# The soft experts' tail: row logits by transposing, mixing stacked in 96 rows, the residual carried by TensorE

## The chip, the cores and the metric

One Trainium2 chip, all 8 NeuronCores. Each core computes one batch element with all the weights; the cores do not exchange data. The metric is the device time in microseconds of the slowest core.

## The reference, cut to what matters

```python
h = concat([tokenizer(x, W), txt], axis=1)           # [640, 192] per batch element
h = h + attention(layernorm(h), ...)                 # unchanged, ends with fused @ Wo + bo
X = layernorm(h)                                     # then the soft experts, 32 slots (8 experts x 4)
Xn = X / (|X| + 1e-6);  sp = slot_params / (|slot_params| + 1e-6) * scale
logits = Xn @ sp                                     # [640, 32]
D = softmax(logits, over the 640 rows)               # dispatch
C = softmax(logits, over the 32 slots)               # combine
X_tilde = D.T @ Xn                                   # [32, 192], slot contents
H = gelu(X_tilde @ W_down + b_down)                  # per expert, 24 hidden each
Y_tilde = H @ W_up + b_up                            # [32, 192]
h = h + C @ Y_tilde                                  # [640, 192], the output
```

## The kernel before, in words

The 640 rows are five tiles of 128. The body, up to about 318 us, computes features, queries, attention and the fused projection in a software pipeline of slots `k`, each engine with its own queue written out by hand (the blocks at the end of the listing). The order of operations on an engine is the order of the calls there; engines wait for each other by semaphores (`wait_ge`, `then_inc`), and one engine's operations run strictly in that order.

The change lies in the tail, the class `SoftExperts`. Tiles 0 to 3 are part 0, tile 4, which the attention delivers last, is part 1. Its steps, with the line of the profile in brackets:

- `turn` [L1371] transposes normalised rows on TensorE, `store_turned` [L1453] moves them to SBUF on ScalarE (`xt`).
- `slot_logits` [L1382] multiplies slots by `xt`: logits with the 32 slots in the partitions, `lt`. `row_logits` [L1390] multiplies `xt` by slots: the same logits with rows in the partitions, `lc`. Both are fp32, two matmuls each (192 = 128 + 64 channels), and every fp32 matmul is two instructions in the trace.
- Dispatch softmax: `first_maximum`, `maximum` [L1310] on VectorE, `exp_dispatch` [L1458] on ScalarE with the sum read from its accumulator, `turn_dispatch` [L1397] back to rows, `dispatch` [L1333, L1335] the reciprocal of the sums and the move to SBUF.
- Combine softmax: `shift_combine` [L1317, L1318], `exp_combine` [L1463], `divide_combine` [L1325 to L1327], `turn_combine` [L1412], and the split in bfloat16 high and low parts by `high_combine` [L1472, ScalarE] and `low_combine` [L1341, VectorE].
- `gather` [L1405] makes the slot contents, moved by `first_of_contents` [L1476, ScalarE] and `rest_of_contents` [L1346, VectorE]; `down` [L1419, L1422], the gelu `hidden` [L1481], `turn_hidden` [L1427], `mask_hidden` [L1352], `up` [L1433, L1436], and the bfloat16 split of the outputs by `high_outputs` [L1485] and `low_outputs` [L1357].
- `mix` [L1445]: per tile three matmuls over 32 rows, high x high, high x low and low x high. `add_to_h` [L1363] adds to h in VectorE, in three groups (tiles 0 and 1, 2 and 3, 4), and `store` [L1491] issues one DMA for each from SyncE's queue.
- `warm_gelu` [L1467] is an activation of one element that makes ScalarE load the gelu table behind the exponentials. A table load shows as ACT_TABLE_LOAD under the line of the activation it precedes.
- `keep_warm` [L1595] issues matmuls of the identity with itself, whose result nobody reads, between steps: each is two instructions of 128 columns.

Around the tail's start, the attention's last tile goes through `normalize_y` [L1055, VectorE], `turn_y` [L871, TensorE], `fused_gelu` [L954, ScalarE], `low_y` [L1063], `project_out` [L887, L891], `add_to_h` [L1070]. `slot_logits(0)` is called in slot `FUSED`, the slot of the last fused projection, and `row_logits(0)` in slot `LAST_Y`, that of the last `turn_y`.

Of the kernel before, what the change touches and what calls it, by code (L numbers as in the profile page):

```python
# [1204 lines left out]
class SoftExperts:  # L1205
# [15 lines left out]
    DRAWN = ((0, 2), (2, 4), (4, TILES))  # L1221

    def __init__(self, nc, ex, rows, slots, ps, h, ident, att, out, sem):
# [10 lines left out]
        self.ct_hi, self.ct_lo = (slots.take(NTOK, dt=BF16)[self.SLOTS] for _ in range(2))  # L1234
        self.hr = slots.take(self.HALL)[self.SLOTS]
        self.yr_hi, self.yr_lo = (slots.take(DIM, dt=BF16)[self.SLOTS] for _ in range(2))
# [11 lines left out]
        names = ("pads chain aggr var roots norm turned xt_ready lt lc nmax exped rrec dturned dt_ready xtilde xd_first xd_rest "  # L1248
                 "cshift cexp cready cturned ct_hi_ready ct_lo_ready down hid hturned ht_ready up yr_hi_ready yr_lo_ready "
                 "mixed added out_done").split()  # L1250
# [62 lines left out]

    def shift_combine(self, dve, part):
# [16 lines left out]
    def dispatch(self, dve):  # L1331
        dve.wait_ge(self.s["exped"], 1)
        self.nc.vector.reciprocal(self.rs, self.rs).then_inc(self.s["rrec"], 1)  # L1333
        dve.wait_ge(self.s["dturned"], 1)
        self.nc.vector.tensor_copy(self.dt.rearrange("p t n -> p (t n)"), self.dturned_at).then_inc(self.s["dt_ready"], 1)  # L1335

    def low_combine(self, dve, part):
# [3 lines left out]
        self.nc.vector.tensor_tensor(self.ct_lo[:, cols], self.ct_at[part], self.ct_hi[:, cols],  # L1341
# [13 lines left out]
    def low_outputs(self, dve):  # L1355
        dve.wait_ge(self.s["yr_hi_ready"], 1)
        self.nc.vector.tensor_tensor(self.yr_lo, self.up_at, self.yr_hi, ALU.subtract).then_inc(self.s["yr_lo_ready"], 1)  # L1357

    def add_to_h(self, dve, n):
        first, stop = self.DRAWN[n]  # L1360
        dve.wait_ge(self.s["mixed"], n + 1)
        mixed = self.ps[:, n, 0:(stop - first) * DIM].rearrange("p (t d) -> p t d", d=DIM)
        self.nc.vector.tensor_tensor(self.h[:, first:stop, :], mixed, self.h[:, first:stop, :], ALU.add).then_inc(self.s["added"], 1)  # L1363
# [137 lines left out]
def early_fusion_kernel(nc, a, out):  # L1501

    with ExitStack() as ctx:
# [64 lines left out]
        with nc.Block() as block:  # L1568
# [21 lines left out]
            def _(pe):  # L1590
# [42 lines left out]
                for k in range(slot_at(kv.STEPS), att.SLOTS.stop):  # L1633
# [5 lines left out]
                    if k == LAST_Y:  # L1639
                        experts.row_logits(pe, 0)  # L1640
# [286 lines left out]
```

## Time and profile before

| | |
|---|---|
| three runs | 350.14, 350.9, 393.31 us; median 350.9 |
| the profiled execution | 350.0 us |
| its span on the slowest core | 348.3 us (the eight: 345.7 to 348.3) |
| mean granted TensorE clock by core | 0.980 to 0.994 of full |
| TensorE busy, share of the span | 94% |
| VectorE, ScalarE, GpSimd | 76%, 77%, 53% |

Times of rows are microseconds from the start of the span of their core. A granted clock of 1.00 is TensorE's full clock, 2.4 GHz, and 0.50 its lower level, 1.2 GHz. The end of a matmul is modelled, and a group of matmuls includes the last one's tail; where the next operation starts tells more of how long TensorE was held. "PEld" rows are weight loads, which overlap matmuls.

### The profile page before, as it was taken

Reading aid. Unit: us, or ns where it says so; the run is one execution under the profiler, and the core shown is the slowest. Engines: PE = TensorE matmul, PEld = TensorE weight load, DVE = VectorE, ACT = ScalarE, POOL = GpSimd, SP = SyncE. Lnnn points to the kernel's source line nnn. Section 1 sums busy time; section 2 is a strip of 40 time slices with the busy share of each in tenths; the row PEclk is TensorE's granted clock in tenths of the full one; section 3 lists DMA queues with packets and bytes.
Section 4 is the critical chain, followed back from the end, with each engine's and each line's share of the span. In section 5 each row is a group of like instructions: output and inputs, shape, how many; then the busy total and the mean of one; then the engine's idle time right before and its main releaser. Section 6 shows DMA issues by size and latency. Waiting matters only on the chain.

```text
span 348.3 us, 7544 instructions; the slowest of 8 cores (345.7 to 348.3 us)
## 1 busy us (share of the span) xinstructions
PE 328.1 (94%) x2769; PEld 233.9 (67%) x2769; DVE 265.2 (76%) x549; ACT 267.3 (77%) x454; POOL 185.6 (53%) x188
## 2 busy tenths in 40 slices
PE   0898999999999999998999999999999999899996
PEld 0775886687778776665667666676676666564864
DVE  2799979978869897899968788687977788544432
ACT  4999999959479988988798888979888887701340
POOL 4000400026999998999876657565666666400000
PEclk9999999999999999999999999999999999999895
DMA  7999989759100122212221213122132124220001
GB/s 176 313 308 355 320 224 308 260 143 283 53 0 3 26 45 47 47 24 48 48 42 28 47 31 62 26 45 47 24 48 39 36 42 58 35 47 0 0 2 56
DMA packets 41012, 32.61 MB, mean 94 GB/s; under 512 B 34128, under 2 KB 35344, under 8 KB 40720
## 3 DMA queue, kind: packets, MB, share of 16 engines
q1 hardware_dynamic: 40976, 32.14, 35.1%
q8 instruction: 22, 0.36, 0.6%
q14 instruction: 14, 0.11, 0.2%
HBM read 23.77 MB, written 0.49 MB: 70 GB/s over the span
## 4 chain that ended last, share of the span: by engine, by line
PE 80%; issue 6%; DVE 6%; ACT 4%; DMA 1%; POOL 1%; POOLq 0%; SPq 0%; DVEq 0%; ACTq 0%
PE banks L853 33%; PE banks L248 10%; PE banks L816 3%; PE banks L524 3%; PE banks L420 3%; PE banks L260 3%; PE banks L833 2%; PE banks L834 2%; PE banks L835 2%; PE banks L802 2%; PE banks L805 2%; PE banks L803 2%; PE banks L806 2%; PE banks L804 2%; ACT sources L938 2%
## 5 line engine op out<-in xcount | busy, mean ns | idle before, releaser
L853 PE MATMUL banks<-large,sources 128*128 128x384 bf16 x720 | 128.6, 331 | 1.8 <-DVE sources L1042 1.8
L938 ACT ACTIVATE sources<-banks,fixed 64x384 f32<-64x384 f32 x160 | 106.6, 666 | 19.4 <-PE banks L816 17.2
L853 PEld LDWEIGHTS banks<-large,sources 128*128 128x128 bf16 x720 | 66.6, 96 | 50.2 <-issue 2.0
L1118 POOL TENSOR_TENSOR sources<-sources 128x384 bf16<-128x384 f32 x80 | 68.4, 861 | 39.4 <-ACT sources L938 38.9
L1111 POOL TENSOR_TENSOR heads<-heads,fixed 128x6 f32<-128x6 f32 x40 | 58.9, 1471 | 8.8 <-DVE heads L1003 8.8
L248 PE MATMUL banks<-large 128*128 128x384 bf16 (+1 forms) x252 | 45.5, 336 | 11.3 <-ACT large L179 10.8
L248 PEld LDWEIGHTS banks<-large 128*128 128x128 bf16 (+1 forms) x252 | 30.5, 131 | 23.5 <-issue 12.6
L662 POOL TENSOR_TENSOR large<-large 128x768 bf16<-128x768 f32 (+1 forms) x26 | 39.9, 1548 | 3.9 <-DVE fixed L341 3.9
L1003 DVE TENSOR_REDUCE heads<-heads 128x6 f32<-128x390 f32 x40 | 22.3, 557 | 24.4 <-ACT heads L925 24.2
L317 POOL TENSOR_TENSOR fixed<-fixed 128x2 f32<-128x2 f32 (+1 forms) x3 | 1.6, 517 | 65.6 <-DVE fixed L332 65.6
L1009 DVE TENSOR_TENSOR heads<-heads 128x384 f32<-128x384 f32 x40 | 30.5, 762 | 0.0
L1031 DVE TENSOR_TENSOR sources<-sources 128x384 bf16<-128x384 f32 x40 | 22.9, 572 | 8.4 <-ACT sources L948 8.3
L217 DVE TENSOR_TENSOR large<-large 128x1536 bf16<-128x1536 f32 x15 | 26.2, 1748 | 2.5 <-ACT large L180 2.4
L925 ACT ACTIVATE heads<-heads 128x384 f32<-128x384 f32 x40 | 21.0, 526 | 8.4 <-DVE heads L989 7.2
L833 PE MATMUL banks<-fixed,sources 128*128 128x65 bf16 x240 | 26.1, 193 | 1.1 <-POOL sources L1118 1.0
L989 DVE SCALAR_TENSOR_TENSOR heads<-heads 128x384 f32<-128x384 f32 x40 | 26.4, 661 | 0.0
L834 PE MATMUL banks<-fixed,sources 128*128 128x65 bf16 x240 | 26.2, 193 | 0.0
L835 PE MATMUL banks<-fixed,sources 128*128 128x65 bf16 x240 | 26.1, 193 | 0.0
L948 ACT ACTIVATE sources<-sources 128x384 bf16<-128x384 f32 x40 | 20.8, 519 | 5.6 <-DVE sources L1023 5.6
L833 PEld LDWEIGHTS banks<-fixed,sources 128*128 128x128 bf16 x240 | 22.4, 98 | 3.8 <-POOL sources L1118 1.2
L834 PEld LDWEIGHTS banks<-fixed,sources 128*128 128x128 bf16 x240 | 22.1, 98 | 2.3
L1023 DVE TENSOR_TENSOR sources<-banks,heads 128x384 f32<-128x384 f32 x40 | 22.3, 558 | 1.4
(172 smaller groups left out, 636.7 us busy)
## 6 DMA issues: line engine op xcount, KB each, us to landing
large<-in_wf SPq DMA_DIRECT2D x24, 384.0 KB, 8.8
large<-in_tok_w SPq DMA_DIRECT2D x9, 576.0 KB, 13.1
sources<-in_wq_t SPq DMA_DIRECT2D x1, 3072.0 KB, 27.8
large<-in_x SPq DMA_DIRECT2D x6, 384.0 KB, 12.9
kv_weights<-in_kv_w SPq DMA_DIRECT2D x1, 1536.0 KB, 23.8
sources<-sources SPq DMA_TRANSPOSE x40, 2.8
large<-in_wo SPq DMA_DIRECT2D x1, 576.0 KB, 13.6
fixed<-in_bf SPq DMA_DIRECT2D x1, 384.0 KB, 16.0
```

Of the source, the lines that this page charges most:

```text
L217: self.nc.vector.tensor_tensor(self.low[:, m % self.LOWS], self.feat[:, n % self.FEATS], self.high(n), ALU.subtract).then_inc(self.lows, 1)
L248: last = self.nc.tensor.matmul(out, lhs, rhs, start=i == 0 and c == 0 and k == 0, stop=whole and ends and k == self.SLOTS - 1, skip_group_ ...
L662: self.nc.gpsimd.tensor_tensor(lo, words, hi, ALU.subtract).then_inc(self.pool_lo, 1)
L833: mm(out, ph, self.kv.hi[:, hd, :], start=n == 0, stop=False, skip_group_check=True)
L834: mm(out, ph, self.kv.lo[:, hd, :], start=False, stop=False, skip_group_check=True)
L835: last = mm(out, pl, self.kv.hi[:, hd, :], start=False, stop=n == self.SIX - 1, skip_group_check=True)
L853: last = self.nc.tensor.matmul(self.ps_y[:, half, 0:self.HC], lhs, rhs[:, c, half * self.HC:(half + 1) * self.HC], start=c == 0 and n == 0 ...
L938: last = self.nc.scalar.activation(self.phi[sign * DH:(sign + 1) * DH, k % 2, :, head, :], self.turned_at(k)[rows, 0:self.PAIRS * P].rearr ...
L989: self.nc.vector.scalar_tensor_tensor(out=q, in0=self.total[:, k % 2].unsqueeze(2).broadcast_to([P, self.SIX, DH]), scalar=1.0 / DH, in1=q ...
L1009: self.nc.vector.tensor_tensor(self.z[:, k % 2], self.q[:, k % self.QRING], self.ssq[:, k % self.SQRING].unsqueeze(2).broadcast_to([P, sel ...
L1111: self.nc.gpsimd.tensor_tensor(var, var, self.rows.half[:, 0:self.SIX], ALU.pow).then_inc(self.s["q_rstd"], 1)
L1118: self.nc.gpsimd.tensor_tensor(self.phi_lo[:, k % 2, :, head], self.phi[:, k % 2, :, head], self.phi_hi[:, k % 2, :, head], ALU.subtract). ...
```

## The change

- `row_logits` no longer multiplies. `slot_logits`' result is copied to SBUF (`move_logits` on ScalarE for part 0, `move_last_logits` on VectorE for part 1) and transposed, one instruction per tile.
- `slot_logits(0)` moves behind the last `turn_y`; four keep-warm matmuls stand in its old place. `row_logits(0)` moves behind the last projection, `row_logits(1)` behind `gather`; `turn_combine(0)` ahead of `turn_dispatch`, with three keep-warm matmuls between.
- The combine weights and slot outputs are stacked in 96 partitions: weights (high, high again, low), outputs (high, low, high again). The copies "again" are made by ScalarE (`again_combine`, `high_outputs`). `mix` is then one matmul per tile.
- `carry` multiplies h by the identity (fp32) into the banks of the mix, which accumulates on it; five such matmuls take the places of keep-warm ones. The additions become copies, `move_to_h` on VectorE for the first and third group and `move_to_h_too` on ScalarE for the second.
- ScalarE's and VectorE's orders in the tail are rewritten, as the last part of the diff shows.

```diff
     def dispatch(self, dve):
-        dve.wait_ge(self.s["exped"], 1)
-        self.nc.vector.reciprocal(self.rs, self.rs).then_inc(self.s["rrec"], 1)
         dve.wait_ge(self.s["dturned"], 1)
         self.nc.vector.tensor_copy(self.dt.rearrange("p t n -> p (t n)"), self.dturned_at).then_inc(self.s["dt_ready"], 1)
+        self.nc.vector.reciprocal(self.rs, self.rs).then_inc(self.s["rrec"], 1)
...
+    def move_last_logits(self, dve):
+        cols = slice(self.PARTS[1][0] * P, NTOK)
+        dve.wait_ge(self.s["exped"], 1)
+        self.nc.vector.tensor_copy(self.lt_sb[:, cols], self.lt[:, cols]).then_inc(self.s["lt_moved"], 1)
...
     def row_logits(self, pe, part):
         first, stop = self.PARTS[part]
-        sl = self.ex['sl']
+        pe.wait_ge(self.s["lt_moved"], part + 1)
         for t in range(first, stop):
-            for k, rows in self.CHUNKS:
-                last = self.nc.tensor.matmul(self.lc[part][:, t - first, :], self.xt[rows, k, t * P:(t + 1) * P], sl[rows, k, :],
-                                             start=k == 0, stop=k == 1)
+            last = self.nc.tensor.transpose(self.lc[part][:, t - first, :], self.lt_sb[:, t * P:(t + 1) * P],
+                                            self.ident[self.SLOTS, self.SLOTS])
         last.then_inc(self.s["lc"], 1)
...
     def mix(self, pe):
...
         for n, (first, stop) in enumerate(self.DRAWN):
             for t in range(first, stop):
-                out, cols = self.ps[:, n, (t - first) * DIM:(t - first + 1) * DIM], slice(t * P, (t + 1) * P)
-                for i, (lhs, rhs) in enumerate(((self.ct_hi, self.yr_hi), (self.ct_hi, self.yr_lo), (self.ct_lo, self.yr_hi))):
-                    last = self.nc.tensor.matmul(out, lhs[:, cols], rhs, start=i == 0, stop=i == 2)
+                last = self.nc.tensor.matmul(self.mixed_at(n)[:, t - first], self.ct[stack, t * P:(t + 1) * P], self.yr[stack],
+                                             start=False, stop=t == stop - 1, skip_group_check=True)
             last.then_inc(self.s["mixed"], 1)
+
+    def carry(self, pe, tiles):
+        for t in tiles:
+            n = next(n for n, (first, stop) in enumerate(self.DRAWN) if first <= t < stop)
+            first = self.DRAWN[n][0]
+            self.nc.tensor.matmul(self.mixed_at(n)[:, t - first], self.ident, self.h[:, t, :], start=t == first, stop=False,
+                                  skip_group_check=True)
...
+    def move_logits(self, act):
+        cols = slice(0, self.PARTS[0][1] * P)
+        act.wait_ge(self.s["lt"], 1)
+        self.nc.scalar.activation(self.lt_sb[:, cols], self.lt[:, cols], ACT.Copy).then_inc(self.s["lt_moved"], 1)
...
+    def again_combine(self, act, part):
+        first, stop = self.PARTS[part]
+        cols = slice(first * P, stop * P)
+        act.wait_ge(self.s["ct_hi_ready"], part + 1)
+        self.nc.scalar.activation(self.ct[self.STACK[1], cols], self.ct[self.STACK[0], cols],
+                                  ACT.Copy).then_inc(self.s["ct_again"], 1)
...
                     if k == FUSED:
                         experts.turn(pe, 0)
+                        keep_warm(SPARE_LOGITS, 4)
+                    if k == LAST_Y:
                         experts.slot_logits(pe, 0)
-                    if k == LAST_Y:
-                        experts.row_logits(pe, 0)
-                keep_warm(SPARE_FUSED, 10)
+                keep_warm(SPARE_FUSED, 1)
+                experts.row_logits(pe, 0)
+                keep_warm(SPARE_FUSED, 9)
                 experts.turn(pe, 1)
+                keep_warm(SPARE_FUSED, 1)
                 experts.slot_logits(pe, 1)
+                experts.turn_combine(pe, 0)
+                keep_warm(SPARE_CONTENTS, 3)
+                experts.turn_dispatch(pe)
+                keep_warm(SPARE_CONTENTS, 1)
+                experts.gather(pe)
                 experts.row_logits(pe, 1)
-                experts.turn_combine(pe, 0)
-                keep_warm(SPARE_CONTENTS, 4)
-                experts.turn_dispatch(pe)
-                keep_warm(SPARE_LOGITS, 1)
-                experts.gather(pe)
+                experts.down(pe)
+                experts.carry(pe, range(0, 1))
                 experts.turn_combine(pe, 1)
-                experts.down(pe)
-                keep_warm(SPARE_LOGITS, 1)
+                experts.carry(pe, range(1, 2))
                 experts.turn_hidden(pe)
-                keep_warm(SPARE_LOGITS, 1)
+                experts.carry(pe, range(2, 3))
                 experts.up(pe)
-                keep_warm(SPARE_LOGITS, 2)
+                experts.carry(pe, range(3, TILES))
                 experts.mix(pe)
...
+                experts.move_logits(act)
                 experts.exp_combine(act, 0)
                 experts.store_turned(act, 2)
                 experts.exp_dispatch(act)
+                experts.high_combine(act, 0)
                 experts.exp_combine(act, 1)
                 experts.warm_gelu(act)
-                experts.high_combine(act, 0)
                 experts.first_of_contents(act)
+                experts.hidden(act)
                 experts.high_combine(act, 1)
-                experts.hidden(act)
+                experts.again_combine(act, 0)
+                experts.again_combine(act, 1)
                 experts.high_outputs(act)
+                experts.move_to_h_too(act, 1)
...
-                    if k == att.SLOTS.stop - 1:
-                        experts.shift_combine(dve, 0)
-                    if k == LAST_Y:
-                        experts.first_maximum(dve)
...
+                experts.shift_combine(dve, 0)
+                experts.normalize(dve, 2)
+                experts.first_maximum(dve)
                 experts.divide_combine(dve, 0)
-                experts.normalize(dve, 2)
                 experts.maximum(dve)
+                experts.move_last_logits(dve)
+                experts.dispatch(dve)
                 experts.shift_combine(dve, 1)
-                experts.dispatch(dve)
+                experts.rest_of_contents(dve)
                 experts.divide_combine(dve, 1)
-                experts.rest_of_contents(dve)
                 experts.low_combine(dve, 0)
+                experts.mask_hidden(dve)
                 experts.low_combine(dve, 1)
-                experts.mask_hidden(dve)
                 experts.low_outputs(dve)
-                for n in range(len(experts.DRAWN)):
-                    experts.add_to_h(dve, n)
+                experts.move_to_h(dve, 0)
+                experts.move_to_h(dve, 2)
```

## Rows read from the trace of the kernel before

**Rows 1.** Spans and clocks by core: us from first to last instruction, mean granted TensorE clock.
```profile
core 0: 346.0 us, clock 0.991
...
core 5: 347.9 us, clock 0.984
...
core 7: 348.3 us, clock 0.980
```

**Rows 2.** Chain that ended last, slowest core: start us, us, what.
```profile
308.44 9.20 PE banks L853 x54
```

**Rows 3.** Busy time by stretch, core 5; busy (x) PE PEld DVE ACT POOL, PEclk, DMA, GB/s.
```profile
325.00:329.00 4.00, 4.00 (x40) 3.96 (x40) 2.73 (x11) 1.42 (x2) 0.62 (x1) 1.00 0.00 0
...
335.00:337.00 2.00, 1.73 (x21) 1.49 (x20) 0.53 (x3) 0.55 (x3) 0.00 (x0) 0.99 0.00 0
...
339.00:341.00 2.00, 2.00 (x8) 1.08 (x7) 0.28 (x2) 0.00 (x0) 0.00 (x0) 0.50 0.00 0
```

**Rows 4.** Busy time by stretch, core 0, the same columns.
```profile
325.00:329.00 4.00, 4.00 (x28) 3.83 (x28) 2.10 (x8) 1.55 (x2) 0.00 (x0) 0.66 0.00 0
...
339.00:341.00 2.00, 1.92 (x12) 1.35 (x12) 0.35 (x3) 0.34 (x2) 0.00 (x0) 1.00 0.00 0
```

**Rows 5.** Timeline, core 5, ahead of the last projection: start us, us, engine, line, operation.
```profile
320.07 2.02 PE L1382 MATMUL banks<-kv_weights,ex_sl 128*32 128x512 f32 x4 [0.74 <-ACT kv_weights L1453]
...
320.83 0.68 DVE L1055 TENSOR_SCALAR sources<-sources,heads 128x768 f32<-128x768 f32 x1 [0.94 <-POOL heads L1126]
...
322.02 0.88 PE L871 MATMUL banks<-ident,sources 128*128 128x128 f32 x6
...
322.74 2.66 PE L1390 MATMUL banks<-ex_sl,kv_weights 128*128 128x32 f32 x16
...
325.33 0.69 PE L887 MATMUL banks<-large,sources 128*128 128x192 bf16 x6
...
326.89 2.42 PE L1595 MATMUL banks<-ident 128*128 128x128 f32 x20
```

**Rows 6.** Timeline, core 5, from the last tile's logits to the contents.
```profile
332.31 0.19 DVE L1317 TENSOR_REDUCE kv_weights<-banks 128x1 f32<-128x32 f32 x1 [0.16 <-PE banks L1390]
...
332.88 0.18 ACT L1458 ACTIVATION_READ_ACCUMULATOR large<-banks,large 32x1 f32 x1
...
332.97 0.21 ACT L1463 ACTIVATE kv_weights<-kv_weights 128x32 f32<-128x32 f32 x1
...
333.20 1.28 ACT L1467 ACT_TABLE_LOAD   x1
...
333.63 0.49 PE L1397 MATMUL banks<-ident,large 32*128 32x32 f32 x5
...
336.48 0.20 ACT L1476 ACTIVATE kv_weights<-banks 128x32 f32<-128x32 f32 x1 [1.31 <-PE banks L1405]
```

**Rows 7.** Timeline, core 5, from `down` to the stores.
```profile
336.82 0.70 PE L1419 MATMUL banks<-ex_wd,kv_weights 128*32 128x192 f32 x2 [0.27 <-ACT kv_weights L1476]
...
338.09 0.80 PE L1595 MATMUL banks<-ident 128*128 128x128 f32 x2
...
338.82 0.36 PE L1427 MATMUL banks<-ident,large 32*128 32x32 f32 x2
...
341.26 1.22 PE L1595 MATMUL banks<-ident 128*128 128x128 f32 x4
...
342.42 2.58 PE L1445 MATMUL banks<-large 32*128 32x192 bf16 x15
...
343.59 0.56 DVE L1363 TENSOR_TENSOR h<-banks,h 128x384 f32<-128x384 f32 x1 [1.52 <-PE banks L1445]
...
344.17 1.85 SPq L1491 DMA_DIRECT2D out<-h  x3
...
344.55 0.84 DVE L1363 TENSOR_TENSOR h<-banks,h 128x384 f32<-128x384 f32 x2 [0.40 <-PE banks L1445]
```

**Rows 8.** Timeline, core 0, `down`.
```profile
337.70 0.48 PE L1419 MATMUL banks<-ex_wd,kv_weights 128*32 128x192 f32 x2 [0.27 <-ACT kv_weights L1476]
```

More of the change, by code:

```diff
@@ L1221 @@
     DRAWN = ((0, 2), (2, 4), (4, TILES))
+    MIXED = (0, 1, 4)
+    STACK = tuple(slice(n * NP_, (n + 1) * NP_) for n in range(3))
     def __init__(self, nc, ex, rows, slots, ps, h, ident, att, out, sem):
@@ L1233, in __init__ @@
         self.ed = slots.take(NTOK)[self.SLOTS]
-        self.ct_hi, self.ct_lo = (slots.take(NTOK, dt=BF16)[self.SLOTS] for _ in range(2))
-        self.hr = slots.take(self.HALL)[self.SLOTS]
-        self.yr_hi, self.yr_lo = (slots.take(DIM, dt=BF16)[self.SLOTS] for _ in range(2))
+        self.ct, self.yr = slots.take(NTOK, dt=BF16), slots.take(DIM, dt=BF16)
+        self.hr, self.lt_sb = slots.take(self.HALL)[self.SLOTS], slots.take(NTOK)[self.SLOTS]
         self.top, self.nmax, self.rs, self.warm = slots.take(2)[self.SLOTS], *(slots.take(1)[self.SLOTS] for _ in range(3))
@@ L1247, in __init__ @@
         self.ht_at = [ps[:, 7, 256:256 + NP_], ps[0:self.REST, 7, 256 + NP_:256 + 2 * NP_]]
[L1248 to L1250 removed]
+        names = ("pads chain aggr var roots norm turned xt_ready lt lt_moved lc nmax exped rrec dturned dt_ready xtilde xd_first xd_rest "
+                 "cshift cexp cready cturned ct_hi_ready ct_again ct_lo_ready down hid hturned ht_ready up yr_hi_ready yr_again yr_lo_ready "
+                 "mixed moved_by_vector moved_by_scalar out_done").split()
         self.s = {n: sem("ff_" + n) for n in names}
@@ L1471, in high_combine @@
         act.wait_ge(self.s["cturned"], part + 1)
-        self.nc.scalar.activation(self.ct_hi[:, first * P:stop * P], self.ct_at[part], ACT.Copy).then_inc(self.s["ct_hi_ready"], 1)
+        self.nc.scalar.activation(self.ct[self.STACK[0], first * P:stop * P], self.ct_at[part],
+                                  ACT.Copy).then_inc(self.s["ct_hi_ready"], 1)
+    def again_combine(self, act, part):
[4 more added lines that the diff above has]
+                                  ACT.Copy).then_inc(self.s["ct_again"], 1)
     def first_of_contents(self, act):
@@ L1484, in high_outputs, with move_to_h_too @@
         act.wait_ge(self.s["up"], 1)
-        self.nc.scalar.activation(self.yr_hi, self.up_at, ACT.Copy).then_inc(self.s["yr_hi_ready"], 1)
+        self.nc.scalar.activation(self.yr[self.STACK[0]], self.up_at, ACT.Copy).then_inc(self.s["yr_hi_ready"], 1)
+        act.wait_ge(self.s["yr_hi_ready"], 1)
+        self.nc.scalar.activation(self.yr[self.STACK[2]], self.yr[self.STACK[0]], ACT.Copy).then_inc(self.s["yr_again"], 1)
+    def move_to_h_too(self, act, n):
+        act.wait_ge(self.s["mixed"], n + 1)
+        self.nc.scalar.activation(self.h[:, slice(*self.DRAWN[n]), :], self.mixed_at(n), ACT.Copy).then_inc(
+            self.s["moved_by_scalar"], 1)
     def store(self, sp):
-        for n, (first, stop) in enumerate(self.DRAWN):
-            sp.wait_ge(self.s["added"], n + 1)
+        moved = (("moved_by_vector", 1), ("moved_by_scalar", 1), ("moved_by_vector", 2))
+        for (first, stop), (name, count) in zip(self.DRAWN, moved):
+            sp.wait_ge(self.s[name], count)
             sp.dma_start(self.out[first:stop].rearrange("t p d -> p t d"), self.h[:, first:stop, :]).then_inc(self.s["out_done"], 16)
```

18 lines of the change are left out of this document (11 added, 7 removed).

## The prediction, made before the changed kernel was seen

> **What bounds the kernel now.** Read the spans of the cores first [rows 1]: the eight end within 2.6 us of each other, and the time is the slowest one's, 348.3 us of span in an execution that took 350.0 us, so 1.7 us lie around the span. Then the chain that ended last [rows 2]: up to about 318 us it is the fused projection's run of matmuls, the body, which the change leaves alone. Behind it comes a tail of some 30 us in which the last tile's output projection, the soft experts and the stores follow each other, one engine handing to the next, with nothing large beside them. Every microsecond on that chain counts in full; everything else in the tail is free. So the change is priced as a new chain of handovers, not by busy shares.
>
> The granted clock by stretches comes next, since it decides what TensorE's part of the tail costs. On core 5 it is at its full level (2.4 GHz) from 325 to 337 us and at half (1.2 GHz) from there on, in spite of keep-warm matmuls [rows 3]; on core 0 it is mostly at half around 325 to 329 and full at the end [rows 4]. Core 5 then needs 11.1 us from `down` to its end (336.82 to 347.9), core 0 8.3 us (337.70 to 346.0) [rows 1, 7, 8]. I sum on core 5: it lost nothing in front and all of it behind, which is the case I expect of the latest core after the change.
>
> **The change part by part.**
>
> *Front: what stands before the last projection.* Before, `slot_logits` of the first four tiles runs ahead of the last `turn_y`. The normalised y is ready at 320.83 + 0.68 = 321.51, but `turn_y` begins only at 322.02 [rows 5], because those four long passes hold TensorE; behind `turn_y`, `row_logits` takes 322.74 to 325.33, and the projection begins when it is through. Now four keep-warm matmuls stand in the old place. They are 8 passes of about 0.11 us (twenty took 2.42 with the last one's tail, at 326.89), through before 321.51, so `turn_y` starts 0.46 us earlier; `slot_logits`, 1.95 us from its start to the next operation (320.07 to 322.02), takes the place of 2.59 us of `row_logits`. Gain 0.46 + 0.64 = **1.1 us**. Next in line would be y's gelus, which end with `turn_y` 0.46 us earlier and are not late. `row_logits` of these tiles is now four transposes behind the projection with one keep-warm matmul fewer beside them; VectorE has its statistics to do meanwhile, so they are hidden, unless the clock is at half there (then up to 0.5 us). ScalarE's copy of the logits falls behind the gelus, ahead of the exp table load, which was idle time. The moved `shift_combine(0)` (two short operations) fits into GpSimd's root, `first_maximum` and `divide_combine(0)` into the time in which the last tile is turned, copied and multiplied; by my count VectorE is free 0.2 us before `maximum` needs it. Nothing.
>
> *Up to the gather.* The dispatch exponential is ready at 332.88 + 0.18 = 333.06, but `turn_dispatch` starts at 333.63 [rows 6], behind `row_logits(1)`, `turn_combine(0)` and four keep-warm matmuls. The change takes `row_logits(1)` and one of the four away: `turn_dispatch` then waits for the exponential alone. Gain **0.5 us**. VectorE has one more copy here (32x128), done while the transposes run; the reciprocal moves behind the copy that the gather waits for.
>
> *From the gather to `down`: a wait takes the place of those removed.* `row_logits(1)` now stands behind `gather` on TensorE, and it starts this sequence: transpose, VectorE's `shift_combine(1)`, ScalarE's `exp_combine(1)`, then `warm_gelu` with its table load, and only then, on the same queue, `first_of_contents`, for which `down` waits. Before, the table load ran at 333.20, over a microsecond ahead of need; `first_of_contents` began at 336.48, straight behind the gather, and `down` at 336.82 [rows 6, 7]. Now the queue holds it back by: transpose 0.1; maximum and subtraction, 0.19 each with their gaps 0.45; exponential 0.21; table load 1.28; `warm_gelu` and gaps 0.15. That is **+2.2 us**, and TensorE stands idle for all but 0.1 of it. The bounds are 2.0 and 2.4. It hits because ScalarE works its queue in order.
>
> A rule to weigh here. In [rows 6] the load starts 0.02 us after the activation ahead of it ends (332.97 + 0.21 = 333.18, load at 333.20), and lasts 1.28 us. The Trainium skill, "ScalarE: Activation LUTs", section "What ACT_TABLE_LOAD costs", states 1283 ns for the load, as here, and a drain of about 1380 ns beside it. By that rule the switch would cost 1.4 us more.
>
> *From `down` to the mix: carrying h by TensorE.* The five tiles of h now go through TensorE as fp32 matmuls with the identity, two passes of 192 columns each, in the place of keep-warm pairs of 128 columns. The nearest price: four keep-warm passes at the half clock take 341.26 to 342.42 = 1.16 us [rows 7]. A pass of 128 columns is 0.11 at the full clock, so 0.21 at half; four are 0.85, which leaves 0.3 for the changeover to the next operation. One carried tile is then 0.65 + 0.3. Between `down` and `turn_hidden` there was one keep-warm pair, 338.09 to 338.82 = 0.73 us, about what the gelu needs; now there are two carries and a transpose, 0.95 + 0.25 + 0.95 = 2.15, so +1.4 (without changeovers +0.8). Ahead of `up` one carry for one pair: +0.2 (0). Ahead of the mix two carries for four passes, +0.4 (0.1). Sum **+1.9 us** at the half clock, bounds 0.9 and 2.0; at the full one everything halves and the waits of the other engines cover most of it: about +0.5. ScalarE's copies of the combine weights and of the outputs into the stack lie beside this; the last is as long as VectorE's `low_outputs`, which already stands there.
>
> *The mix and the end.* Fifteen matmuls become five, each over 96 rows. Core 5 starts at 342.42; VectorE's first addition begins after six matmuls at 343.59, the second after twelve at 344.55 [rows 7]: 0.16 us a matmul and 0.37 behind the last. With five, the three groups are complete at 0.53, 0.85 and 1.01 us. VectorE's first copy, taken at the 0.56 of the addition, ends at 1.09, and ScalarE's beside it at about 1.4. The stores then follow each other on SyncE, 0.41 us of issue each: 1.12, 1.53, 1.94. From the third issue (about 345.6) to the span's end were 2.3 us. New end: 1.94 + 2.3 = 4.2 us after the mix starts, against 347.9 - 342.42 = 5.5. Gain **1.2 us** (at the full clock about 0.5): most of the ten saved matmuls, but the queue of stores is next.
>
> **The sum** on core 5: 347.9 - 1.1 - 0.5 + 2.2 + 1.9 - 1.2 = 349.2 us of span, against 348.3 for the slowest before; with 1.7 around it 350.9. The profiled execution lay 0.1 to 0.9 below the two close runs of the three (350.14 and 350.9), so I add 0.3: **351.2 us**. For core 0 the same terms give 346.0 + 1.3, plus about 2.5 for an end now at half, less what its front no longer loses, about 349.
>
> **The rivals.**
> - *Slower: the clock is at half in front too.* Cores 0 and 5 differ in 325 to 329 by 0.66 against 1.00 of granted clock [rows 3, 4]. TensorE now waits about 1.2 us ahead of `turn_y`. If the latest core falls there, its projection (18 matmuls, 1.56 us at the full clock, 325.33 to 326.89 [rows 5]) takes up to 1.5 us more, and the ten keep-warm matmuls and four transposes end after the last tile is ready: +0.5 to +1. It decides for slower than before from 0.5 us of loss on. Against it: dense 512-column passes now stand just ahead of the projection, where 16 passes of 32 columns stood when core 0 fell. Time 352.9 us. The Trainium skill, "TensorE: Matmul & The Clock Gate", section "Part 4: PE-mode transpose", states that transposes don't count as work for the clock in the way matmuls do; by that rule the edit from `row_logits` to transposes speaks for this rival. No row here separates the two kinds.
> - *Faster: the clock is full again before the mix.* The carries are full 128x128 matmuls and leave no gap. Core 0 shows what the end is worth at the full clock: 8.3 against 11.1 us. With the smaller carry price and the smaller gain at the mix that is 2 to 3 us less: 348.7. Against it: core 5 stayed at half with TensorE at 2.00 of 2.00 us busy [rows 3], and there now is an idle stretch of over 2 us just ahead.
> - *A longer switch.* The gelu load may hold the queue longer when the next operation is ready behind it: before, only the tiny `warm_gelu` followed, and nobody waited for it. Held for as long again as the load's own 1.28 us, the time is 352.5. Against it: `exp_combine`'s own switch in front and this one show 1.28 us and no more [rows 6]. The drain stated above would be this rival.
> - *The table load isn't where I put it.* If it lands ahead of `exp_combine(1)`'s wait, or the switch overlaps it, 1.3 us come back: 349.9. Against: the exponential needs the other table.
>
> **How the numbers follow.** The forecast has 0.5 (350.4 to 352.2 by the bounds of its terms and a start of the tail that differs by several tenths between cores), the half clock in front 0.15, the full clock at the end 0.23, the longer switch 0.05, the load elsewhere 0.07. The range takes in all but the outer parts of the two clock cases: 348.5 to 353.0. Two per cent, about what a measurement of this kernel can tell from no change, are 7 us; none of these cases moves it so far. Same 0.97, 0.015 on either side.
>
> **What would show it.** The last projection starts about 1.1 us earlier against the end of the body; `turn_dispatch` starts with the exponential's end; the gelu table load lies between the gather and `first_of_contents`, which waits over 2 us with TensorE idle; `turn_hidden` waits for TensorE's own queue rather than for the gelu; two store issues stand back to back. If TensorE's clock is full from `down` on in the slowest core, or at half in 325 to 329, the prediction errs by the amounts above.

## The result, and the profile after

Twelve runs of the changed kernel had a median of 351.47 us, twelve of the kernel before beside them 350.61. The ratio is 1.0028, interval 1.0018 to 1.0038: about 1.0 us slower, which is "same" by the measure of two per cent, as forecast. A few executions fell into a slow state in which the cores of a die show a lower clock (397.07 us; 393.31 and 369.2 before), so the medians are of all runs, and the ratios here and below leave those runs out. The forecast was 351.2, from a sum that put the change at 0.9 us over the slowest span before.

The eight spans after are 348.0 to 349.6 us; these are three of them, to stand against [rows 1]:

```profile
core 5: 348.9 us, clock 0.982
core 6: 349.6 us, clock 0.983
core 7: 348.0 us, clock 0.987
```

The span is measured here from the first `turn` of the experts (318.30 before, 317.83 after, core 5), which takes out when the body ended. Core 5 divides so, in us:

| stretch, by TensorE's starts | before | after | difference | predicted |
|---|---|---|---|---|
| first `turn` to last projection | 7.03 | 6.03 | -1.00 | -1.1 |
| to `turn_dispatch` | 8.30 | 7.79 | -0.51 | -0.5 |
| to `gather` | 0.92 | 0.91 | 0 | 0 |
| to `down` | 2.27 | 4.51 | +2.24 | +2.2 |
| to `mix` | 5.60 | 7.28 | +1.68 | +1.9 |
| to the end of the span | 5.48 | 4.55 | -0.93 | -1.2 |
| whole tail | 29.60 | 31.07 | +1.47 | +1.3 |

The front, core 5's timeline, answering [rows 5]:

```profile
321.10 0.87 PE L871 MATMUL banks<-ident,sources 128*128 128x128 f32 x6 [1.34 <-DVE sources L1055]
...
321.90 2.02 PE L1389 MATMUL banks<-kv_weights,ex_sl 128*32 128x512 f32 x4
...
323.86 0.69 PE L887 MATMUL banks<-large,sources 128*128 128x192 bf16 x6
...
325.76 0.43 PE L1397 MATMUL banks<-ident,large 32*128 32x32 f32 x4
...
326.12 2.27 PE L1633 MATMUL banks<-ident 128*128 128x128 f32 x18
```

`turn_y` no longer stands behind `slot_logits`; the projection begins when `slot_logits` is through, as before it began behind `row_logits`. The row logits of four tiles, 2.59 us ahead of the projection before, are 0.36 us behind it (325.76 to 326.12).

From the dispatch exponential to `down`, answering [rows 6]:

```profile
331.41 0.18 ACT L1480 ACTIVATION_READ_ACCUMULATOR large<-banks,large 32x1 f32 x1
...
331.65 0.49 PE L1404 MATMUL banks<-ident,large 32*128 32x32 f32 x5 [0.30 <-ACT large L1480]
...
332.56 1.89 PE L1412 MATMUL banks<-kv_weights 128*128 128x32 f32 x20
...
334.38 0.24 PE L1397 MATMUL banks<-ident,large 32*128 32x32 f32 x1
...
334.88 0.19 DVE L1324 TENSOR_TENSOR kv_weights<-banks,kv_weights 128x32 f32<-128x32 f32 x1
...
335.11 0.23 ACT L1485 ACTIVATE kv_weights<-kv_weights 128x32 f32<-128x32 f32 x1 [3.04 <-DVE kv_weights L1324]
335.36 1.28 ACT L1489 ACT_TABLE_LOAD   x1
...
336.65 0.20 ACT L1489 ACTIVATE large<-large 32x1 f32<-32x1 f32 x1
336.76 0.17 ACT L1506 ACTIVATE kv_weights<-banks 128x32 f32<-128x32 f32 x1
...
337.07 0.82 PE L1426 MATMUL banks<-ex_wd,kv_weights 128*32 128x192 f32 x2 [2.45 <-ACT kv_weights L1506]
```

`turn_dispatch` starts 0.06 us after the accumulator is read. Then read downwards from the gather: transpose, subtraction, exponential, table load, warm-up, contents, `down`, each starting within some hundredths or a tenth of a microsecond of the one above. The gather's matmuls ended at 334.45; `first_of_contents` started at 336.76.

From `down` to the stores, answering [rows 7]:

```profile
338.46 1.01 PE L1462 MATMUL banks<-h,ident 128*128 128x192 f32 x2
...
339.26 0.42 PE L1419 MATMUL banks<-ident,kv_weights 128*32 128x128 f32 x1
...
339.48 0.85 PE L1462 MATMUL banks<-h,ident 128*128 128x192 f32 x2
...
340.26 0.36 PE L1434 MATMUL banks<-ident,large 32*128 32x32 f32 x2
...
340.55 1.01 PE L1462 MATMUL banks<-h,ident 128*128 128x192 f32 x2
...
341.49 0.85 PE L1440 MATMUL banks<-ex_wu,kv_weights 128*32 128x192 f32 x2
...
342.91 1.65 PE L1462 MATMUL banks<-h,ident 128*128 128x192 f32 x4
...
344.35 1.01 PE L1453 MATMUL banks<-large 96*128 96x192 bf16 x5
...
344.92 0.84 DVE L1370 COPY h<-banks 128x384 f32<-128x384 f32 x2 [1.20 <-PE banks L1453]
345.24 0.49 ACT L1521 ACTIVATE h<-banks 128x384 f32<-128x384 f32 x1 [1.51 <-PE banks L1453]
345.50 1.45 SPq L1529 DMA_DIRECT2D out<-h  x3
```

`turn_hidden` starts at 340.26, 1.22 us after its input (the gelu runs from 338.63 to 339.04): TensorE's own queue, two carries and a transpose, holds it. The three groups of the mix are ready within half a microsecond, but SyncE issues its three stores one after the other.

The clock, core 5, answering [rows 3]; in 335 to 337 TensorE has no matmul at all:

```profile
325.00:329.00 4.00, 3.91 (x35) 3.51 (x33) 2.88 (x12) 1.20 (x3) 0.70 (x1) 1.00 0.00 0
...
333.00:335.00 2.00, 1.62 (x19) 1.47 (x18) 0.31 (x3) 0.00 (x0) 0.00 (x0) 1.00 0.00 0
335.00:337.00 2.00, 0.00 (x0) 0.00 (x0) 1.39 (x6) 1.79 (x4) 0.00 (x0) 0.75 0.00 0
...
339.00:341.00 2.00, 2.00 (x8) 1.33 (x7) 0.31 (x3) 1.14 (x4) 0.00 (x0) 0.50 0.00 0
```

At 339 to 341 all eight cores are at half, of which three were full before; cores 0, 4 and 7 come back to full between 341 and 345, the others not before their last matmul. In front it is the other way round: at 321 to 329 all eight are full, where five of eight had fallen. So the change moved the loss from one place to the other. Core 7, the slowest before, had lost in both: it took 16.85 us from the first `turn` to `turn_dispatch`, where core 5 took 15.33. This is why the longest tail of the eight grew by only 0.3 us (30.84 to 31.16) while core 5's grew by 1.47.

### The profile page after: what moved, and what is told of

Same layout as the page of the kernel before. It is cut to its first block, busy times and chain, and to the rows that moved or that the text cites. A ratio compares the mean times of both kernels' runs of the same rounds, so it can differ in the third digit from the quotient of the medians.

```text
span 349.6 us, 7520 instructions; the slowest of 8 cores (348.0 to 349.6 us)
## 1 busy us (share of the span) xinstructions
PE 326.0 (93%) x2754; PEld 232.0 (66%) x2754; DVE 265.0 (76%) x549; ACT 269.9 (77%) x459; POOL 185.7 (53%) x188
## 4 chain that ended last, share of the span: by engine, by line
PE 80%; DVE 6%; issue 5%; ACT 5%; DMA 1%; POOL 1%; POOLq 0%; SPq 0%; DVEq 0%; ACTq 0%
PE banks L853 33%; PE banks L248 10%; PE banks L816 3%; PE banks L524 3%; PE banks L420 3%; PE banks L260 3%; PE banks L833 2%; PE banks L834 2%; PE banks L835 2%; PE banks L802 2%; PE banks L805 2%; PE banks L803 2%; PE banks L806 2%; PE banks L804 2%; ACT sources L938 2%
## 5 line engine op out<-in xcount | busy, mean ns | idle before, releaser
L248 PE MATMUL banks<-large 128*128 128x384 bf16 (+1 forms) x252 | 46.5, 341 | 11.6 <-ACT large L179 11.3
L248 PEld LDWEIGHTS banks<-large 128*128 128x128 bf16 (+1 forms) x252 | 31.7, 135 | 23.3 <-issue 13.0
L197 DVE SCALAR_TENSOR_TENSOR large<-large 128x768 f32<-128x768 f32 x18 | 18.2, 1017 | 7.6 <-ACT large L171 6.6
```

The lines of the kernel that those rows point to most:

```text
L248: last = self.nc.tensor.matmul(out, lhs, rhs, start=i == 0 and c == 0 and k == 0, stop=whole and ends and k == self.SLOTS - 1, skip_group_ ...
```

## The experiments

Each ran beside the kernel before on its own chip, so times are compared by the ratio. None of the ratios is as much as two per cent from 1; what is told apart here are tenths of a per cent, by the intervals and by the stretches of the profiles. "Tail" is the longest of the eight from first `turn` to end, "full" the number of cores whose stretches from `down` to `mix` have the length of the full clock throughout, both from the profile.

| kernel | us | ratio, interval | tail | full |
|---|---|---|---|---|
| before | 350.61 | 1 | 30.84 | 3 |
| changed | 351.47 | 1.0028, 1.0018 to 1.0038 | 31.16 | 0 |
| e1 row logits early | 349.20 | 0.9967, 0.9954 to 0.9979 | 29.26 | 1 |
| e2 no warm-up | 349.37 | 0.9983, 0.9973 to 0.9993 | 29.83 | 0 |
| e3 no carry | 349.52 | 0.9983, 0.9973 to 0.9992 | 29.82 | 0 |
| e4 idle filled | 348.50 | 0.9954, 0.9942 to 0.9967 | 29.15 | 6 |
| e8 filled by transposes | 348.59 | 0.9942, 0.9929 to 0.9955 | 28.99 | 7 |
| e5 = e1 and e3 | 347.62 | 0.9917, 0.9902 to 0.9932 | 27.67 | 1 |
| e6 = e5, gather filled | 348.05 | 0.9930, 0.9913 to 0.9947 | 28.54 | 5 |
| e9 = e5, waits filled | 347.23 | 0.9904, 0.9881 to 0.9927 | 27.62 | 5 |
| e10 = e9, gather filled | 346.60 | 0.9884, 0.9860 to 0.9908 | 26.00 | 8 |
| e7 front alone | 354.05 | 1.0108, 1.0089 to 1.0127 | 33.62 | 4 |
| e11 front unwarmed | 353.95 | 1.0098, 1.0077 to 1.0120 | 34.02 | 0 |
| e12 before, filled | 348.77 | 0.9956, 0.9940 to 0.9971 | 28.94 | 8 |

**e1: the last row logits ahead of the gather.**

```diff
-                experts.gather(pe)
                 experts.row_logits(pe, 1)
+                experts.gather(pe)
```

> The changed kernel with row_logits(1) ahead of the gather instead of behind it, nothing else moved. My theory (ScalarE's queue held by the late last row's exponential and the gelu table load): the load now runs beside the gather, first_of_contents follows the gather within 0.3 us, and down starts 2.0 us earlier than in the changed kernel; 349.4 us, about 1.1 us under the kernel before. Rival (the longer road to down comes from the transposed logits or from the new order of VectorE): the interval from the gather's start to down stays above 4 us and the time at 351.4. If the idle stretch was also what took the clock to half, down to end shrinks too and the time is 347.

Core 5's timeline:

```profile
332.51 0.24 PE L1397 MATMUL banks<-ident,large 32*128 32x32 f32 x1
...
332.68 1.89 PE L1412 MATMUL banks<-kv_weights 128*128 128x32 f32 x20
...
333.24 0.23 ACT L1485 ACTIVATE kv_weights<-kv_weights 128x32 f32<-128x32 f32 x1 [1.15 <-DVE kv_weights L1324]
333.49 1.28 ACT L1489 ACT_TABLE_LOAD   x1
...
334.89 0.17 ACT L1506 ACTIVATE kv_weights<-banks 128x32 f32<-128x32 f32 x1
...
335.20 0.82 PE L1426 MATMUL banks<-ex_wd,kv_weights 128*32 128x192 f32 x2 [0.63 <-ACT kv_weights L1506]
```

The load runs beside the gather; gather to `down` is 2.52 us instead of 4.51. The transpose, now ahead of the gather, costs 0.1 us there, so the tail is 1.9 us shorter. My theory of the queue stands. That the clock would stay up with the long idle stretch gone does not: seven of eight cores still fell somewhere from 333 on.

**e2: without `warm_gelu`** (the line `experts.warm_gelu(act)` out).

> The changed kernel without warm_gelu, so that the gelu table load stands in front of the hidden gelu itself, behind first_of_contents. My theory: first_of_contents waits for the last row's exponential alone, 1.5 us less; down starts 1.5 us earlier and runs beside the load; the gelu starts when the load is through, about 335.6 + 1.3 = 336.9 on the clock of core 5 of the changed kernel instead of 338.6, so 1.6 us gained: 349.8 us. Rival (a switch holds the queue longer than its 1.28 us when something waits): the gelu starts 1.3 us later than that and hardly anything is gained, 351.2.

```profile
335.51 0.18 ACT L1506 ACTIVATE kv_weights<-banks 128x32 f32<-128x32 f32 x1
...
335.83 0.48 PE L1426 MATMUL banks<-ex_wd,kv_weights 128*32 128x192 f32 x2 [0.95 <-ACT kv_weights L1506]
...
336.72 1.28 ACT L1511 ACT_TABLE_LOAD   x1 [1.04 <-PE banks L1429]
...
338.02 0.41 ACT L1511 ACTIVATE large<-banks,large 32x192 f32<-32x192 f32 x1
```

`down` came 1.5 us sooner, as expected. But the load did not run beside it: it started at 336.72, only when the gelu's input was complete, and not at 335.7. So the gelu came 0.9 us sooner instead of 1.6. The tail of core 5 is nevertheless 2.07 us shorter (29.00), for two things that I had not counted: `down` still ran at full clock, and the two carries now run beside the load, so that `turn_hidden` starts 0.05 us after its input instead of 1.22. On core 4, where the clock fell before `down`, the tail is only 1.3 us shorter (29.83). That the time fell by about the 1.6 us expected is thus partly luck. In this order the kernel is better without `warm_gelu`; with the row logits early (e1) it keeps the load off the path altogether and is faster still, 0.9967 against 0.9983. No run has the early row logits without it.

The rival of a longer switch is out. In the changed kernel work waits on both sides of the load: the exponential ends at 335.34, the load runs from 335.36 to 336.64, and the next activation starts at 336.65. The drain that the prediction weighed beside the load's 1.28 us does not show there, nor here, where the gelu starts 0.02 us after the load.

**e3: the residual by VectorE again.**

```diff
-                experts.carry(pe, range(0, 1))
                 experts.turn_combine(pe, 1)
-                experts.carry(pe, range(1, 2))
+                keep_warm(SPARE_LOGITS, 1)
...
-        self.nc.vector.tensor_copy(self.h[:, slice(*self.DRAWN[n]), :], self.mixed_at(n)).then_inc(...)
+        self.nc.vector.tensor_tensor(rows, self.mixed_at(n), rows, ALU.add).then_inc(...)   # n = 0, 1, 2
```

The mix then starts its own sum instead of adding to the carried rows, and all three stores wait for VectorE.

> The changed kernel with the residual added by VectorE again: five carried tiles out, keep-warm matmuls in their places (1, 1 and 2), the mix still stacked in 96 rows, three additions on VectorE instead of two copies there and one on ScalarE. My theory (carries hold TensorE at the half clock): down to turn_hidden 2.2 instead of 3.2 us, turn_hidden to up 1.0 instead of 1.2, up to mix 2.6 instead of 2.9, and about 0.1 us lost at the end because VectorE takes the second group: 350.2 us, 1.3 under the changed kernel. Rival (the carries keep nothing waiting, the length is that of the half clock alone): 351.5.

```profile
339.30 0.36 PE L1435 MATMUL banks<-ident,large 32*128 32x32 f32 x2
...
342.81 0.96 PE L1454 MATMUL banks<-large 96*128 96x192 bf16 x5
```

On core 5 `down` to `turn_hidden` is 2.14 us (3.19 with the carries), to `up` 1.02 (1.23), to `mix` 2.49 (2.86): 1.63 us. `mix` to the end is 4.49, against 4.55 with the copies. So the carries cost 1.6 us and the copies, split over two engines, gave nothing back: the stores' queue ends last either way. The 0.93 us gained at the end belong to the stacking alone.

**e4 and e8: TensorE's idle stretch filled**, by eight keep-warm matmuls, or by sixteen transposes, behind `row_logits(1)`.

```diff
                 experts.row_logits(pe, 1)
+                keep_warm(SPARE_LOGITS, 8)          # e8: 16 x nc.tensor.transpose(bank, ident, ident)
                 experts.down(pe)
```

> The changed kernel with eight keep-warm matmuls (16 passes) behind row_logits(1), in TensorE's idle stretch of 2.5 us ahead of down. Theory A (the idle stretch takes the clock to half): the slowest core stays at full clock to its end, the passes take 1.7 us and hide, down to end is 8 to 9 us instead of 11.8: 348.5 us. Theory B (the clock falls for what runs before it, the gather's short columns): it is at half all the same, the passes take 3.4 us, down is 1 us late: 352.4 us.

> The changed kernel with the idle stretch ahead of down filled by 16 transposes of the identity, as many passes of as many columns as the 8 keep-warm matmuls of the earlier fill, which held the full clock to the end on 6 of 8 cores. If transposes count as matmuls do for the clock: the same, 348.5 us. If they don't (the rule of the Trainium skill, TensorE: Matmul & The Clock Gate, Part 4: PE-mode transpose): the clock is at half behind the gather on nearly all cores, and the passes then take 3.4 us and make down about 1 us late: 351.5 to 352.5 us.

Busy time by stretch, e4 on core 4:

```profile
335.00:337.00 2.00, 1.77 (x16) 1.58 (x15) 1.53 (x7) 1.69 (x4) 0.00 (x0) 1.00 0.00 0
...
339.00:341.00 2.00, 2.00 (x12) 1.32 (x12) 0.66 (x4) 1.25 (x4) 0.00 (x0) 1.00 0.00 0
```

and e8 on core 3:

```profile
335.00:337.00 2.00, 2.00 (x22) 1.92 (x22) 1.04 (x7) 0.91 (x2) 0.00 (x0) 1.00 0.00 0
...
339.00:341.00 2.00, 2.00 (x13) 1.27 (x12) 0.56 (x3) 1.45 (x4) 0.00 (x0) 1.00 0.00 0
```

With the filling, `down` is as late as in the changed kernel, yet the end comes 3 us sooner on the cores that stay full (tails of 27.8 to 28.1). Six and seven of eight do; on the others the clock fell already in 333 to 335 and came back at 337 to 339. So filling this stretch keeps the clock up, where taking it away (e1) did not: in e1 TensorE still had shorter waits and the gather's short matmuls there, and seven cores fell. Transposes hold it as well as matmuls, seven cores at full clock behind sixteen of them. On core 7, which had fallen ahead of them, they ran at half (334.02 to 337.13), and the clock was back at 339. That decides, for fp32 transposes of this size, against the rule of the Trainium skill, "TensorE: Matmul & The Clock Gate", "Part 4: PE-mode transpose", by which they would not count in the same way.

**e5: e1 and e3 together.**

> Both suspected costs of the changed kernel taken out: row_logits(1) ahead of the gather, and the residual added by VectorE again with keep-warm matmuls for the carries; the front order, the transposed row logits and the mix in 96 rows stay. If the two costs add (2.0 and 1.65 us measured alone), the tail from the first turn to the end is 31.1 - 3.65 = 27.5 us on a core at half clock and the time 347.6 us, 0.993 of the kernel before. Rival (they cover each other, a shorter road to down leaves the additions in the way): no better than the better of the two alone, 349.2.

The costs add: 27.4 to 27.7 us of tail on the five cores at half from `down` to `mix`, 0.9917 of before.

**e6, e9, e10: what keeps the clock.** To e5, e9 adds keep-warm matmuls in waits, e6 in the gather and behind it, e10 both:

```diff
                 experts.turn(pe, 1)
-                keep_warm(SPARE_FUSED, 1)
+                keep_warm(SPARE_FUSED, 2)                        # e9, e10
...
-                keep_warm(SPARE_CONTENTS, 3)
+                keep_warm(SPARE_CONTENTS, 5)                     # e9, e10
...
                 experts.gather(pe)                               # e6, e10: one in the middle of each half
+                keep_warm(SPARE_LOGITS, 1)                       # e6, e9, e10
```

> The kernel with both costs out, and one keep-warm matmul after the third matmul of each half of the gather and one behind it (in all 6 passes, 0.65 us at full clock). Theory A (the clock falls because of the gather's 32-column matmuls, since it fell on 7 of 8 cores even where no idle stretch stood): more cores, at least 5 of 8, stay at full clock to the end; down is 0.5 us later and the end 2.5 us sooner: 346.5 to 347 us. Theory B (so little filling doesn't change it): half clock on most cores, 348.1.

> The best kernel so far (row_logits(1) ahead of the gather, residual on VectorE; 347.6 us, half clock at the end on 7 of 8 cores in its profile) with TensorE's waits filled: two keep-warm matmuls instead of one behind turn(1), five instead of three ahead of turn_dispatch, one more behind the gather. At the full clock all of it lies in waits of 0.4 to 0.5 us. Theory A (the gaps ahead of the gather help to take the clock down): fewer cores fall and the time is 346.0 to 347.0 us. Theory B (only the gather's short columns and the stretch behind them count): half clock on as many cores, and up to 0.3 us lost where the fill is too long: 347.6 to 347.9.

> The same with one keep-warm matmul in the middle of each half of the gather as well, 0.43 us on the path at the full clock. In the earlier run with these two, 5 of 8 cores kept the full clock and the three others set the time, 348.05 us. Theory A (density over the whole stretch decides): all 8 cores stay full, the tail is 25.8 us on each and the time 346.3 us. Theory B: two or three cores still fall and the slowest sets 348.

In the profiles each filling alone kept five of eight cores full, which gained nothing clear: e6's fallen cores set the time, 348.05, in spite of tails of 25.8 on the others, and for e9 the interval overlaps e5's. Together they kept all eight until the mix had started, and e10 is the fastest kernel of this study, 0.9884 of before. Its interval still overlaps e5's and e9's, but the four runs in its ratio (345.99 to 346.76) all lie below e5's four on the same chip (347.31 to 347.87). The fill costs 0.25 us behind the start of the gather (to `down` 2.77 instead of 2.52) and 0.07 ahead of it.

The mean clocks of the cores in the other runs say the same. In e6 one to three cores were at 0.982 to 0.985 in every run, and one was enough for 348.18. In e9 two to four were below 0.990, but for one run in which no core was below 0.996, and that is its fastest, 346.26. In e10's four no core was below 0.996. Core 5 of e10:

```profile
333.00:335.00 2.00, 2.00 (x24) 2.00 (x24) 0.17 (x1) 1.71 (x3) 0.00 (x0) 1.00 0.00 0
335.00:337.00 2.00, 1.80 (x13) 1.00 (x12) 1.32 (x5) 0.84 (x4) 0.00 (x0) 1.00 0.00 0
...
339.00:341.00 2.00, 0.57 (x5) 0.37 (x5) 1.29 (x3) 0.01 (x1) 0.00 (x0) 0.94 0.00 0
```

**e7 and e11: the front.** e7 is the kernel before with the front's new order, but `row_logits(0)` still 16 matmul passes, now behind the projection, in the place of nine keep-warm matmuls. e11 is the changed kernel without `keep_warm(SPARE_LOGITS, 4)` ahead of `turn_y`.

> The kernel before with the front part alone: four keep-warm matmuls, then slot_logits(0) behind the last turn_y, row_logits(0) as the matmuls it was but behind the last projection (nine keep-warm matmuls go for it), and VectorE's two operations on them behind its loop. My theory: first turn to last projection 6.0 us instead of 7.0 and full clock in that stretch on all cores; the slowest core ends 1 us sooner: 349.1 us. Rival (the sparse 32-column matmuls take the clock down wherever they stand): the projection is 1 us sooner, but the clock falls behind it, turn_dispatch comes later by up to 1 us and nothing is left: 350.0.

> The changed kernel without the four keep-warm matmuls ahead of the last turn_y, so that TensorE stands idle there for 2.1 us. In every kernel with the new front, all 8 cores of each profile were at full clock from 321 to 329 us; in the kernel before 5 of 8 fell to half there. Theory A (what took it down was the 16 short row_logits passes ahead of the projection, not a want of warming): full clock still, time as the changed kernel's, 351.2 us on this chip. Theory B (the keep-warm matmuls hold it): some cores fall ahead of or in the projection, up to 1.5 us more: 352.5.

e7, core 2:

```profile
326.09 2.66 PE L1390 MATMUL banks<-ex_sl,kv_weights 128*128 128x32 f32 x16
...
328.79 0.29 DVE L1317 TENSOR_REDUCE kv_weights<-banks 128x4 f32<-128x128 f32 x1 [1.53 <-PE banks L1390]
...
330.14 0.44 PE L1371 MATMUL banks<-ident,kv_weights 128*128 128x128 f32 x2 [1.39 <-DVE kv_weights L1300]
```

The projection came the expected 1.0 us sooner, and then all went wrong in two ways, neither of which I had priced. VectorE's `shift_combine(0)` waits for the row logits until 328.79 and has `normalize(2)` behind it: 1.2 us late. And all eight cores fell to half between 328 and 333, four of them staying there or falling again before the mix. Projection to `turn_dispatch` took 11.3 to 11.9 us, against 8.3 on a full core of the kernel before and 7.8 in the changed one. The trace of core 2 separates the two. From the projection to `turn(1)`, still at full clock, it took 5.84 us instead of 4.62, so 1.2 for the order; from `turn(1)` to `turn_dispatch` 5.42 instead of 3.68, so 1.7 for the clock. What took the clock down stays open: the short passes of the row logits, or the 1.39 us of idle time behind them, where nine keep-warm matmuls had stood. So the front's order was only shown to pay with row logits that take 0.4 us and keep-warm matmuls behind them.

e11 against the changed kernel, both core 4, e11 first:

```profile
319.00:321.00 2.00, 0.21 (x2) 0.00 (x0) 1.02 (x3) 0.90 (x2) 0.75 (x2) 1.00 0.00 0
...
323.00:325.00 2.00, 2.00 (x4) 0.18 (x2) 1.12 (x2) 1.24 (x4) 0.00 (x0) 0.50 0.00 0
...
327.00:329.00 2.00, 2.00 (x14) 1.84 (x12) 0.11 (x1) 0.79 (x1) 0.00 (x0) 0.50 0.00 0
```

```profile
319.00:321.00 2.00, 0.66 (x6) 0.47 (x6) 0.79 (x2) 0.23 (x1) 0.75 (x2) 1.00 0.00 0
...
323.00:325.00 2.00, 2.00 (x20) 1.47 (x18) 0.67 (x2) 1.91 (x4) 0.00 (x0) 1.00 0.00 0
```

Five of eight cores fell in 321 to 325, and first `turn` to projection took 7.4 to 7.6 us, 1.4 to 1.6 more, nearly all of it in `slot_logits`, on two cores also in `turn_y`. On three of them the projection then ran at half too (2.85 us instead of 1.56 on core 4) and `turn_dispatch` came another 1.3 to 1.5 us later. I had expected 1.5 us in all. The three others match the changed kernel up to the gather.

**e12: the kernel before with the filling alone** (two keep-warm matmuls behind `turn(1)`, one in each half of the gather, one behind).

> The kernel before with only the filling of the best one: two keep-warm matmuls behind turn(1), one in the middle of each half of the gather, one behind it (0.43 us on the path at full clock). It tells how much of the best kernel's 1.2 per cent is the clock at the end and how much its structure. Theory A (structure and clock both): the cores stay full at the end, but those that fall ahead of the projection still do; the slowest tail is about 29.4 us (core 2's 29.15 and 0.25) against 30.84, so 349.3 us, 0.996 of the kernel before. Theory B (all of it was the clock): 346.6 to 347.5.

All eight cores stay full behind 331, five fall in front as before; 0.9956. Of e10's 1.2 per cent, the clock at the end is thus worth about 0.4, with the cost of the fill taken off. The rest is structure and the clock in front, and the tails divide it: the three cores of e12 that stayed full throughout took 27.35 to 27.46 us, e10's eight 25.78 to 26.00, so the structure is worth about 1.6; e12's five fallen cores took up to 28.94, so the clock in front is worth up to 1.5 on the slowest.

## Why the prediction was right, and where its steps were off

- **The front** (-1.1, measured -1.00) and **the dispatch** (-0.5, measured -0.51): the terms were right, and the covers named for the moved VectorE and ScalarE operations held. The gain of the changed kernel's front is confirmed by its trace; the attempt to run it alone (e7) was too coarse for that.
- **The wait that takes the place of those removed** (+2.2, measured +2.24): right in place, order and size; e1 moved one call and got 2.0 of it back, for 0.1 ahead of the gather.
- **The carries** (+1.9, measured +1.68; by e3 1.63): right in kind, a little too dear. The parts as written (+1.4, +0.2, +0.4) add to 2.0 and not to 1.9; measured, they are +1.19, +0.21 and +0.28. The term that was off is the changeover, taken as 0.3 us behind each carry from a keep-warm row. With 0.64 us for the two passes of a carry, it was 0.16, 0.14 and 0.16 ahead of `turn_combine`, `turn_hidden` and the mix (338.46 to 339.26, 339.48 to 340.26, 342.91 to 344.35 for two), and 0.30 only ahead of `up` (340.55 to 341.49). What makes `up` differ stays open.
- **The mix and the end** (-1.2, measured -0.93): the groups were ready at 0.57 and 0.89 as worked out (0.53, 0.85), but the stores' issues took 0.41 to 0.49 us each, and the third started 2.2 us after the mix, not 1.94. I credited the copies on two engines with nothing extra, and e3 bears that out.
- **The sum**: two terms erred by about as much in opposite directions, the carries by 0.2 too dear and the end by 0.3 too generous, so the total of +1.3 for +1.47 is better than its terms. That 351.2 came so near 351.47 is partly luck: the first `turn` starts anywhere from 317.2 to 318.5 us on the eight cores of the changed kernel, which no step forecasts. Core 5, on which I summed, ended at 348.9 and not at 349.2; the slowest was core 6, whose first `turn` came last.
- **The clock**: half at 339 to 341 on all cores and full in front, as forecast, but one reason was wrong. I argued that the dense passes of `slot_logits` just ahead of the projection would keep it. e11 has the same dense passes and lost it on five cores; what held it were the four keep-warm matmuls, which I had priced only as time.
- **The rivals**: half clock in front is real, but in this order needs the unwarmed gap (e11, 1.0098). Full clock at the end is real, but on more than one core only with filling (e4; one core of e1 and one of e5 kept it without). The longer switch is refuted by the changed kernel's rows and e2. The load elsewhere did not happen.

What stays open: which core falls in a given run where the filling is marginal (e6, e9), and whether the short passes or the idle time behind them took e7's clock down.

## What to carry to other kernels

Where one engine's queue is strictly in order, moving a small step later also moves everything queued behind what waits for it: follow it through each queue, table loads included, before counting what it frees. In a tail of handovers, price idle stretches of TensorE twice, as time and as the clock of what follows. Fillers in waits cost next to nothing here (0.07 us ahead of the gather). They count only when they hold the slowest core: with five of eight cores kept full the ratio was 0.9904 and 0.9930 against 0.9917 without filling, with eight of eight 0.9884. Splitting a final copy over two engines gives nothing where the stores behind it share one queue.

## What the runs showed of the hardware

- An automatic table load ran ahead of a wait in one place (the exponential's in the kernel before, 324.83 on core 5, over 1 us before its input) and behind it in another (e2's `hidden`, which waits for two semaphores): where an automatic load lands has to be read from the trace. What decides between the two was not tested.
- Sixteen fp32 transposes of the identity held the granted clock like eight fp32 matmuls of the same number of passes (1.00 on seven of eight cores).
- At half clock, TensorE at 2.00 of 2.00 us busy was no sign of recovery: the changed kernel's core 5 stayed at 0.50 from 337 to its last matmul, while core 0 of the same execution, as busy (2.00 of 2.00 from 339 to 343), was back at 1.00 from 343 on.
